# First stage of a decoder kernel: the causal mask copied by ScalarE, the sums of absolutes on ScalarE, and one transfer of the maxima

## The chip, the cores and the metric

The kernel runs on one core of a Trainium2 chip. The metric is the device time of one execution in microseconds. A core has TensorE (PE in the profile, its weight loads PEld), VectorE (DVE), ScalarE (ACT), GpSimd (POOL) and SyncE (SP), which here issues the transfers. Each engine runs its own list of instructions in the order in which they were written; between engines, semaphores are waited for.

## The reference

```python
x = x + _L0_xattn_ref(_layernorm(x), ctx_512, Wq, Wkv_expand, Wout)   # 16 heads of 32, causal
x = x + _L0_ffn_ref(_layernorm(x), Wg, W1, W2, W3, bias)              # 8 experts, the best 2
x = x + _L1_xattn_ref(_layernorm(x), ctx_512, ctx_512)                # 32 heads of 16
x = x + _L1_ffn_ref(_layernorm(x), gate_w, down_w, gate_norm_w, down_norm_w)
...
# first attention:
scores = jnp.einsum('bhqd,bhkd->bhqk', qh, kh) * inv_sqrt_d
scores = jnp.where(causal, scores, jnp.finfo(scores.dtype).min)
attn = jax.nn.softmax(scores, axis=-1)
...
# last feed-forward, for each of gate_w and down_w:
scale = 1.0 / jnp.clip(jnp.mean(jnp.abs(w)), 1e-05, None)
wq = jnp.clip(jnp.round(w * scale), -1, 1) / scale
```

`x` is (16, 128, 512): 16 blocks of 128 tokens. `gate_w` is 2816 x 512 and `down_w` 512 x 1408, all in float32. The means of the absolutes of these two are needed before they can be quantised.

## The kernel before

The kernel has three stages: the first attention with the routing (`layer0_attention`), the experts (`experts`), and the last attention and feed-forward (`layer1`). The change is in the first stage alone.

The first stage takes one block of 128 tokens at a time, in a software pipeline. Each engine has a loop over rounds i = 0 to 22 (`ROUNDS = B + 7`), and in each round a list of steps, written out by hand; `run(step, i - 3)` runs a step for block i-3 if there is such a block. That list is the engine's order, and nothing is reordered. For block b the main chain is as follows.

- Round b to b+2: VectorE takes the statistics of x (`stats_1`), GpSimd the inverse deviation, VectorE writes the normed x (`normed_1`, in round b+1). TensorE transposes it into bank T (`x_turn`), ScalarE copies it out (`x_in`); TensorE makes values, queries and keys in bank F, and ScalarE copies each out (`values_in`, `queries_in`, `keys_in`).
- Round b+3: TensorE's `scores` fills the four banks of S, 128 keys by 4 x 512 (16 heads of 128 queries). It first writes the mask into each bank with a matmul of an identity and `mask4` (four of these), then adds 16 matmuls of keys by queries. VectorE takes the maxima over the keys (`maxima`, in its own loop's round b+2), TensorE transposes them into T (`maxima_t`), VectorE reduces them (`lowest`) into `low`. SP moves `low` (64 partitions) to four rows of `lowrow` in four transfers (`lows`), TensorE subtracts them from the scores (`less`), and ScalarE takes the exponentials of all of S (`exps`, 128x2048).
- Round b+4: TensorE sums the exponentials (`sums`) and multiplies with the values (`outputs`); VectorE inverts and scales (`inverses`, `outputs_in`). Round b+5: TensorE projects (`project`), VectorE adds the residual, and the routing of the block follows.

Beside this, TensorE transposes a part of the experts' weights in each round from 6 on (`turn_w`, with k = 0, 1, 2, called W0, W1 and W2 in the text), and ScalarE copies it out (`w_in`). In rounds up to 3 TensorE runs three matmuls into bank N after each step (`warm_up`). Also in each round, SP loads a sixteenth of `gate_w` and of `down_w` into `absn` (`abs_load`, 704 and 352 elements a partition), and VectorE sums their absolutes in two instructions (`abs_sum`, block i-2 in its round i, after `outputs_in`).

Bank T is shared by W1's transpose, the ranks, `x_turn`, `maxima_t`, `x2_turn` and the routing, in that order; `free` makes a step wait until the user ahead of it in that order has been read. For `maxima_t` that is `x_in`, by its semaphore `xT_in`. S is written again once `exps` of the block before is done.

Of the kernel before, what the change touches and what calls it, by code (L numbers as in the profile page):

```python
# [5 lines left out]
P = 128  # L6
ALU = mybir.AluOpType
ACT = mybir.ActivationFunctionType
AX = mybir.AxisListType
# [37 lines left out]
def need(eng, sem, value, alone=False):  # L47

    if isinstance(value, int) and value <= 0:
        return
    eng.wait_ge(sem, value)
    if alone and not isinstance(value, int):
        eng.nop(nofuse=True)
# [89 lines left out]
def layer0_attention(nc, m, x, ctx, Wq, Wkv, Wout, Wg, W1, W2, W3, bias, gate_w, down_w, rows_in, table):  # L145
# [10 lines left out]
    with ExitStack() as stack:  # L156
# [3 lines left out]
        def sem(name):  # L160
            return m["sem"]("a_" + name)
# [4 lines left out]
        def bank(name, n=1):  # L166
# [72 lines left out]
            sem(k) for k in ("k_done", "kT_in", "v_done", "V_in", "q_done", "qT_in"))  # L239
        s_done, max_done, max_t, low_done, less_done, exp_done = (  # L240
            sem(k) for k in ("s_done", "max_done", "max_t", "low_done", "less_done", "exp_done"))
        low_in = sem("low_in")
        sum_done, inv_done, pv_done, OT_in, y_done, x2_done = (
            sem(k) for k in ("sum_done", "inv_done", "pv_done", "OT_in", "y_done", "x2_done"))
        stats2, rs2_done, xn2_done, x2T_t, x2T_in = (
# [48 lines left out]
        def run(step, b, *args):  # L294
            if 0 <= b < B:
                step(b, *args)
# [7 lines left out]
        @block.sync  # L304
        def _(sp):
            sp.dma_start(X[:, 0:2, :], x[0:2].rearrange("b p d -> p b d")).then_inc(ld_x[0], 16)
            sp.dma_start(pre[:, 0:HC, :], Wq.rearrange("(t p) n -> p t n", p=P)).then_inc(ld_wq, 16)
            sp.dma_start(prec[:, 0:4, :], ctx[0:4].rearrange("b p d -> p b d")).then_inc(ld_ctx[0], 16)
            sp.dma_start(prekv, Wkv.rearrange("(t p) n -> p t n", p=P)).then_inc(ld_wkv, 16)
            sp.dma_start(pre[:, HC:2 * HC, :], Wout.rearrange("(t p) n -> p t n", p=P)).then_inc(ld_w, 16)  # L310
            sp.dma_start(preg, Wg).then_inc(ld_w, 16)
            sp.dma_start(brow[:], bias.rearrange("(a n) -> a n", a=1).broadcast_to([P, E])).then_inc(ld_w, 16)
            sp.dma_start(prec[:, 4:B, :], ctx[4:B].rearrange("b p d -> p b d")).then_inc(ld_ctx[1], 16)
            sp.dma_start(X[:, 2:B, :], x[2:B].rearrange("b p d -> p b d")).then_inc(ld_x[1], 16)
            sp.wait_ge(zeroed, 1)
            sp.dma_start(table.rearrange("(p a) c -> p (a c)", p=P), zero).then_inc(filled, 16)

            def load(b):

                e, rows_w = b // 2, slice(b % 2 * P, (b % 2 + 1) * P)  # L320
                for k in range(3):
                    need(sp, w_t[k], b)
                sp.dma_start(wn[:, 0, :], W1[e][rows_w, :]).then_inc(ld_stage, 16)
                sp.dma_start(wn[:, 1, :], W3[e][rows_w, :]).then_inc(ld_stage, 16)
                sp.dma_start(wn[:, 2, :].rearrange("p (t n) -> p t n", n=P),
                             W2[e][:, rows_w].rearrange("(t p) n -> p t n", p=P)).then_inc(ld_stage, 16)

            def abs_load(b):
                need(sp, abs_done, b)
                gf = gate_w.rearrange("(p a) b -> p (a b)", p=P)  # L330
                df = down_w.rearrange("(p a) b -> p (a b)", p=P)
                sp.dma_start(absn[:, 0:GATE_ABS], gf[:, b * GATE_ABS:(b + 1) * GATE_ABS]).then_inc(ld_abs, 16)
                sp.dma_start(absn[:, GATE_ABS:], df[:, b * DOWN_ABS:(b + 1) * DOWN_ABS]).then_inc(ld_abs, 16)

            def lows(b):
                sp.wait_ge(low_done, b + 1)
                need(sp, less_done, b)
                for g in range(HG):
                    sp.dma_start(lowrow[HD0 * g:HD0 * g + 1, :].rearrange("o (n q) -> o n q", q=HD0),
                                 low[16 * g:16 * g + 16, :]).then_inc(low_in, 16)  # L340

            def rows(b):
                sp.wait_ge(xn2_done, b + 1)
                sp.dma_start(rows_in[b * P:(b + 1) * P, :], xn2[:]).then_inc(rows_out, 16)

            for i in range(-0, ROUNDS):
                run(rows, i - 5)
                run(lows, i - 3)
                run(load, i - 5)
                run(abs_load, i - 1)  # L350
            sp.wait_ge(filled, 16)
            sp.wait_ge(rows_out, 16 * B)
# [78 lines left out]
        def _(pe):  # L431
# [53 lines left out]
            def scores(b):  # L485

                p = b % 2
                pe.wait_ge(qT_in, b + 1)
                pe.wait_ge(kT_in, b + 1)
                free(pe, "S", "S", b)  # L490
                for g in range(HG):
                    pe.matmul(S[:, g * 512:(g + 1) * 512], identb[:], mask4[:].rearrange("p a b -> p (a b)"),
                              start=True, stop=False)
                for c in range(HC):
                    for g in range(HG):
                        r = HD0 * g
                        last = pe.matmul(S[:, g * 512 + c * P:g * 512 + (c + 1) * P], kT[r:r + HD0, p, c, :],  # L497
                                         qT[r:r + HD0, p, c, :], start=False, stop=c == HC - 1, tile_position=(r, 0))
                last.then_inc(s_done, 1)

            def maxima_t(b):
# [3 lines left out]

            def less(b):

                pe.wait_ge(low_in, 64 * (b + 1))
                for g in range(HG):
                    r = HD0 * g  # L510
                    last = pe.matmul(S[:, g * 512:(g + 1) * 512], ones[r:r + 1, :], lowrow[r:r + 1, :],
                                     start=False, stop=True, skip_group_check=True, tile_position=(r, 0))
                last.then_inc(less_done, 1)
# [88 lines left out]
        def _(act):  # L602
# [32 lines left out]
            def queries_in(b):  # L635
                act.wait_ge(q_done, b + 1)
                need(act, s_done, b - 1)
                act.copy(qT[:, b % 2], chunked(F)).then_inc(qT_in, 1)

            def exps(b):  # L640
                act.wait_ge(less_done, b + 1)
                need(act, pv_done, b)
                need(act, sum_done, b)
                act.activation(PT.rearrange("p g n -> p (g n)"), S[:], ACT.Exp, scale=SCALE).then_inc(exp_done, 1)
# [6 lines left out]
            def odds(b):  # L651
                act.wait_ge(r_done, b + 1)
                need(act, odds_read, b)
                act.activation(ex[:], T[:, 0:E], ACT.Exp, scale=-1.0).then_inc(odds_done, 1)

            def rank_in(b):
                act.wait_ge(rank_done, b + 1)
# [15 lines left out]
            for i in range(ROUNDS):  # L673
                run(rank_in, i - 6)
                run(w_in, i - 6, 0)
                run(x_in, i - 2)
                run(values_in, i - 2)
                run(x2_in, i - 5)
                run(queries_in, i - 2)
                run(odds, i - 5)  # L680
                run(keys_in, i - 2)
                run(exps, i - 3)
                run(w_in, i - 5, 1)
                run(w_in, i - 5, 2)

        @block.vector
        def _(dve):
# [34 lines left out]
            def lowest(b):  # L722
                n = HG * HC * QB
                dve.wait_ge(max_t, b + 1)
                need(dve, low_in, 64 * b)
                dve.tensor_reduce(low[0:n, :], T[0:n, 0:P].rearrange("p (a q) -> p q a", a=QB), AX.X, ALU.max,
                                  negate=True).then_inc(low_done, 1)

# [70 lines left out]
                dve.tensor_reduce(rowf[:], row[:], AX.X, ALU.add).then_inc(row_done, 1)  # L799
                dve.wait_ge(row_done, b + 1)  # L800

            def abs_sum(b):
                dve.wait_ge(ld_abs, 32 * (b + 1))
                step.mark(dve.tensor_reduce(m["absum"][:, 0, b:b + 1], absn[:, 0:GATE_ABS], AX.X, ALU.add,
                                            apply_absolute_value=True))
                dve.tensor_reduce(m["absum"][:, 1, b:b + 1], absn[:, GATE_ABS:], AX.X, ALU.add,
                                  apply_absolute_value=True).then_inc(abs_done, 1)
                dve.wait_ge(abs_done, b + 1)

            for i in range(ROUNDS):  # L810
                run(normed_2, i - 5)
                run(lowest, i - 3)
                run(inverses, i - 4)
                run(normed_1, i - 1)
                run(outputs_in, i - 4)
                run(abs_sum, i - 2)
                run(places, i - 6)
                run(stats_1, i)
                run(first_pick, i - 5)
                run(second_pick, i - 5)  # L820
                run(residual, i - 4)
                run(stats_2, i - 4)
                run(maxima, i - 2)
# [5 lines left out]
                return t[:, None, :].broadcast_to([P, SLOT_TILES, E])  # L829

            dve.wait_ge(dve_steps, step.n)
            dve.tensor_reduce(asum[:], m["absum"][:], AX.X, ALU.add).then_inc(asum_done, 1)
            dve.wait_ge(cnt_done, 1)
            step.then(dve.tensor_copy(cnt[:, 0:E], S[:, 1024:1024 + E]))
# [926 lines left out]
```

## Time and profile before

| what | us |
|---|---|
| median of 3 runs | 953.87 |
| lowest and highest | 953.16, 956.62 |
| the profiled execution, its own time | 948.02 |
| its span in the trace | 946.2 |
| TensorE busy | 845.9 |
| VectorE busy | 590.0 |
| ScalarE busy | 422.2 |

The span runs from the first to the last instruction of the trace, and all times within the kernel are counted from its start. A row of the timeline gives start, length, engine, line, operation, output and inputs, how many instructions it merges, and in brackets how long the engine sat idle before it and what ended that. The names carry a prefix of their stage, `a_` for the first. `R` stands for a large tile of which several of the first stage's are parts, `PT`, `OT`, `x2T`, `low` and the weights among them. Of TensorE's matmuls a few lack a record.

### The profile page before, as it was taken

Reading aid. Unit: us, or ns where it says so; the run is one execution under the profiler, and the core shown is the slowest. Engines: PE = TensorE matmul, PEld = TensorE weight load, DVE = VectorE, ACT = ScalarE, POOL = GpSimd, SP = SyncE. Lnnn points to the kernel's source line nnn. Section 1 sums busy time; section 2 is a strip of 40 time slices with the busy share of each in tenths; the row PEclk is TensorE's granted clock in tenths of the full one; section 3 lists DMA queues with packets and bytes.
Section 4 is the critical chain, followed back from the end, with each engine's and each line's share of the span. In section 5 each row is a group of like instructions: output and inputs, shape, how many; then the busy total and the mean of one; then the engine's idle time right before and its main releaser. Section 6 shows DMA issues by size and latency. Waiting matters only on the chain. (4 is left out here: it accounts for less than half of the span.)

```text
span 946.2 us, 16689 instructions
## 1 busy us (share of the span) xinstructions
PE 845.9 (89%) x5396; PEld 461.6 (49%) x5444; DVE 590.0 (62%) x1306; ACT 422.2 (45%) x642; POOL 339.4 (36%) x517
## 2 busy tenths in 40 slices
PE   5999999999999729999999999368889999999985
PEld 5566676666665414555545554222334444444442
DVE  1478788878878532444344332434699999898882
ACT  4223334333333212233323222323578887888873
POOL 1001212212222221111111110442479888776673
PEclk9999999999999859999999999756899999999998
DMA  9213223223222223444464431440213132110000
GB/s 323 87 63 98 77 77 121 70 80 115 80 80 80 68 67 101 133 117 131 133 178 133 129 103 61 128 71 12 36 24 58 35 58 47 24 36 14 24 23 34
DMA packets 63556, 78.73 MB, mean 83 GB/s; under 512 B 16168, under 2 KB 35240, under 8 KB 63472
## 3 DMA queue, kind: packets, MB, share of 16 engines
q1 hardware_dynamic: 54976, 59.01, 19.9%
q0 software_dynamic: 8496, 18.65, 9.2%
q8 instruction: 47, 0.77, 0.4%
q14 instruction: 37, 0.30, 0.1%
HBM read 58.45 MB, written 18.79 MB: 82 GB/s over the span
## 5 line engine op out<-in xcount | busy, mean ns | idle before, releaser
L992 PE MATMUL e_H<-W13T,e_xT 128*128 x312 | 142.2, 599 | 0.0
L965 POOL DMA_INDIRECT e_xg<-rows_in,e_ids x39 | 38.5, 988 | 193.3 <-PE e_X L985 155.8
L1606 DVE TRANSPOSE_TENSOR_REDUCE c_part<-c_S 128x64 f32<-128x2048 f32 x32 | 74.0, 2313 | 40.4 <-PE c_S L1361 40.4
L1069 DVE SCALAR_TENSOR_TENSOR e_g<-e_H,e_ids,e_sg 128x256 f32<-128x256 f32 x39 | 18.9, 484 | 120.4 <-ACT e_sg L1028 117.9
L992 PEld LDWEIGHTS e_H<-W13T,e_xT 128*128 128x128 f32 x312 | 56.9, 192 | 57.5 <-issue 57.4
L1006 PE MATMUL e_Y<-W2T,e_gT 128*128 x156 | 75.3, 605 | 1.9 <-DVE e_y L1074 1.4
L540 PE MATMUL a_F<-R 128*128 128x512 f32 x128 | 63.8, 645 | 1.9 <-DVE R L738 1.9
L1313 POOL TENSOR_TENSOR c_hg<-c_h,c_g 128x512 f32<-128x512 f32 (+1 forms) x48 | 62.4, 1300 | 8.6 <-DVE c_h L1672 8.4
L1510 ACT ACTIVATE c_PT<-c_S 128x2048 f32<-128x2048 f32 x32 | 60.2, 1882 | 11.7 <-PE c_S L1372 11.3
L1028 ACT ACTIVATE e_sg<-e_H 128x256 f32<-128x256 f32 x39 | 15.0, 384 | 112.2 <-PE e_H L992 112.2
L732 DVE RECIPROCAL a_inv<-a_N 128x512 f32<-128x512 f32 x16 | 53.7, 3358 | 12.1 <-PE a_N L521 12.1
L481 PE MATMUL a_F<-a_xT,R 128*128 128x128 f32 x512 | 60.0, 275 | 0.1
L481 PEld LDWEIGHTS a_F<-a_xT,R 128*128 128x128 f32 x512 | 58.5, 192 | 1.6 <-issue 1.4
L1074 DVE COPY e_y<-e_Y 128x512 f32<-128x512 f32 x39 | 27.0, 692 | 44.1 <-PE e_Y L1006 44.1
L1361 PE MATMUL c_S<-c_qT,c_kT 16*128 16x512 f32 x256 | 42.8, 742 | 12.3 <-ACT c_PT L1510 10.0
L418 POOL COPY row_in<-a_rowf 128x2 f32<-128x2 f32 x16 | 3.0, 188 | 134.0 <-DVE a_rowf L799 134.0
L718 DVE TRANSPOSE_TENSOR_REDUCE R<-a_S 128x64 f32<-128x2048 f32 x16 | 37.0, 2315 | 17.3 <-PE a_S L497 17.3
L1427 PE MATMUL c_G<-R,c_xqT 128*128 128x512 bf16 (+1 forms) x179 | 43.4, 360 | 4.6 <-DVE c_ga L1663 2.7
L1436 PE MATMUL c_U<-R,c_xqT 128*128 128x512 bf16 (+1 forms) x177 | 42.8, 360 | 4.7 <-ACT c_xqT L1533 1.9
L1445 PE MATMUL c_U<-R,c_hT 128*128 128x512 bf16 x175 | 44.0, 392 | 0.1
L540 PEld LDWEIGHTS a_F<-R 128*128 128x128 f32 x128 | 24.7, 203 | 39.5 <-issue 36.3
L1372 PE MATMUL c_S<-c_qT,c_kT 17*128 17x512 f32 x256 | 38.5, 672 | 5.5 <-DVE c_part L1606 3.3
(232 smaller groups left out, 1756.3 us busy)
## 6 DMA issues: line engine op xcount, KB each, us to landing
a_wn<-in_L_ffn_W SPq DMA_DIRECT2D x48, 256.0 KB, 3.1
slots_out<-e_y SPq DMA_DIRECT2D x39, 256.0 KB, 3.3
a_absn<-in_L_ffn_gate_w SPq DMA_DIRECT2D x16, 352.0 KB, 3.0
e_wst<-in_L_ffn_gate_w SPq DMA_DIRECT2D x22, 256.0 KB, 3.0
rows_in<-a_xn SPq DMA_DIRECT2D x16, 256.0 KB, 2.0
out<-CTX SPq DMA_DIRECT2D x16, 256.0 KB, 2.0
X<-in_x SPq DMA_DIRECT2D x1, 3584.0 KB, 17.0
a_absn<-in_L_ffn_down_w SPq DMA_DIRECT2D x16, 176.0 KB, 3.2
```

What stands on the lines that cost most here:

```text
L481: last = pe.matmul(F[:, g * P:(g + 1) * P], WqT[:, c, g * P:(g + 1) * P], xT[:, c, :], start=(c == 0), stop=(c == HC - 1))
L540: last = pe.matmul(F[:], OT[:, c, :], WoutT[:, c, :], start=(c == 0), stop=(c == HC - 1))
L732: dve.reciprocal(inv[:], N[:]).then_inc(inv_done, 1)
L992: last = pe.matmul(HB[1 - p][:], xT[:, 1 - p, c, :], at(W13T, e, c), start=(c == 0), stop=(c == HC - 1))
L1006: last = pe.matmul(YB[p][:], gT[:, c, :], at(W2T, e, c), start=(c == 0), stop=(c == FC - 1))
L1313: pool.tensor_tensor(hg[:, b % 2, lo:lo + size], h[:, b % 2, lo:lo + size], g2[:, lo:lo + size], ALU.mult).then_inc(hg_done[n], 1)
L1361: last = pe.matmul(S[:, g * 512:(g + 1) * 512], kT[r:r + HD1, b, s, :], qT[r:r + HD1, p, s, :], start=True, stop=True, tile_position=(r, 0))
L1427: last = pe.matmul(GB[:, 0:size], xqT[:, b % 2, c, :], gateT[:, c, lo:lo + size], start=(c == 0), stop=(c == HC - 1))
L1436: last = pe.matmul(UB[:, 0:size], xqT[:, b % 2, c, :], gateT[:, c, INTER + lo:INTER + lo + size], start=(c == 0), stop=(c == HC - 1))
L1445: last = pe.matmul(UB[:], hT[:, b % 2, c, :], downT[:, c, :], start=(c == 0), stop=(c == IC - 1))
L1510: act.activation(PT[:, s, :], S[:], ACT.Exp, scale=SCALE).then_inc(exp_done[s], 1)
L1606: dve.tensor_reduce(part[:, b % 2, :, s, :], S[:].rearrange("p (g n q) -> p g n q", g=4, q=SLOT), AX.X, ALU.max, apply_transpose=True).the ...
```

## The change

Three edits, in the first stage, with every engine's list of steps otherwise kept.

1. The mask. For b = 0 the four mask matmuls stay. For b above 0 they are gone; ScalarE copies `mask4` into all four banks of S in one instruction (`masks`, 128x2048), behind the exponentials of the block before, and `scores` waits for it. ScalarE's list has it right behind `exps` and ahead of W1's and W2's copies.
2. The sums of absolutes. `abs_sum` goes from VectorE to ScalarE, as two activations with an accumulator, each raising `abs_done`. On ScalarE it stands behind W0's copy and ahead of `x_in`.
3. The maxima. The four transfers of `low` become one.

```diff
@@ SP
             def abs_load(b):
-                need(sp, abs_done, b)
+                need(sp, abs_done, 2 * b)
...
-                for g in range(HG):
-                    sp.dma_start(lowrow[HD0 * g:HD0 * g + 1, :].rearrange("o (n q) -> o n q", q=HD0),
-                                 low[16 * g:16 * g + 16, :]).then_inc(low_in, 16)
+                sp.dma_start(lowrow[0:P:HD0, :].rearrange("g (n q) -> g n q", q=HD0), low[0:HG * HC * QB, :]
+                             ).then_inc(low_in, 16)
@@ TensorE, scores
                 free(pe, "S", "S", b)
-                for g in range(HG):
-                    pe.matmul(S[:, g * 512:(g + 1) * 512], identb[:], mask4[:].rearrange("p a b -> p (a b)"),
-                              start=True, stop=False)
+                if b:
+                    pe.wait_ge(mask_in, b)
+                else:
+                    for g in range(HG):
+                        pe.matmul(S[:, g * 512:(g + 1) * 512], identb[:], mask4[:].rearrange("p a b -> p (a b)"),
+                                  start=True, stop=True)
@@ TensorE, less
-                pe.wait_ge(low_in, 64 * (b + 1))
+                pe.wait_ge(low_in, 16 * (b + 1))
@@ ScalarE
+            def masks(b):
+                if b == 0:
+                    return
+                act.wait_ge(exp_done, b)
+                act.copy(S[:].rearrange("p (g n) -> p g n", g=HG),
+                         mask4[:].rearrange("p a b -> p (a b)")[:, None, :].broadcast_to([P, HG, H])).then_inc(mask_in, 1)
...
+            def abs_sum(b):
+                act.wait_ge(ld_abs, 32 * (b + 1))
+                act.activation(absn[:, 0:GATE_ABS], absn[:, 0:GATE_ABS], ACT.Abs, accum_out=m["absum"][:, 0, b:b + 1]
+                               ).then_inc(abs_done, 1)
+                act.activation(absn[:, GATE_ABS:], absn[:, GATE_ABS:], ACT.Abs, accum_out=m["absum"][:, 1, b:b + 1]
+                               ).then_inc(abs_done, 1)
@@ ScalarE, its list of steps
                 run(w_in, i - 6, 0)
+                run(abs_sum, i - 2)
                 run(x_in, i - 2)
                 run(values_in, i - 2)
...
                 run(exps, i - 3)
+                run(masks, i - 2)
                 run(w_in, i - 5, 1)
@@ VectorE
-            def abs_sum(b):
-                dve.wait_ge(ld_abs, 32 * (b + 1))
-                step.mark(dve.tensor_reduce(m["absum"][:, 0, b:b + 1], absn[:, 0:GATE_ABS], AX.X, ALU.add,
-                                            apply_absolute_value=True))
-                dve.tensor_reduce(m["absum"][:, 1, b:b + 1], absn[:, GATE_ABS:], AX.X, ALU.add,
-                                  apply_absolute_value=True).then_inc(abs_done, 1)
-                dve.wait_ge(abs_done, b + 1)
...
                 run(outputs_in, i - 4)
-                run(abs_sum, i - 2)
                 run(places, i - 6)
```

The score matmuls also pass `skip_group_check=True`, VectorE's `lowest` waits for 16 instead of 64 of `low_in` for each block, and VectorE waits for all of `abs_done` before it adds up the sums at the end of the stage.

## Rows read from the trace of the kernel before

**Rows 1.** The page: busy time, share of the span, instructions.

```profile
PE 845.9 (89%) x5396; PEld 461.6 (49%) x5444; DVE 590.0 (62%) x1306; ACT 422.2 (45%) x642; POOL 339.4 (36%) x517
```

**Rows 2.** Windows: length, busy PE, PEld, DVE, ACT, POOL, granted clock, DMA share, GB/s.

```profile
150.00:175.00 25.00, 24.47 (x254) 16.63 (x249) 18.82 (x40) 9.48 (x17) 6.09 (x15) 1.00 0.25 76
```

**Rows 3.** Timeline of one full round.

```profile
162.70 3.70 PE L540 MATMUL a_F<-R 128*128 128x512 f32 x8
162.83 1.88 ACT L644 ACTIVATE R<-a_S 128x2048 f32<-128x2048 f32 x1 [0.52 <-PE a_S L511]
...
166.89 0.81 PE L492 MATMUL a_S<-a_mask,identb 128*128 128x512 bf16 x3
...
167.63 1.17 PE L497 MATMUL a_S<-a_qT,a_kT 32*128 32x128 f32 x32
...
171.06 0.59 ACT L666 COPY W13T<-a_F 128x512 f32<-128x512 f32 x1 [0.98 <-PE a_F L441]
...
171.54 0.59 ACT L623 COPY a_xT<-a_T 128x512 f32<-128x512 f32 x1
...
172.66 0.27 PE L504 MATMUL a_T<-ident,R 128*64 128x128 f32 x1
...
173.28 3.34 SPq L339 DMA_DIRECT2D a_lowrow<-R  x4
...
179.85 1.14 PE L511 MATMUL a_S<-a_lowrow,ones 1*128 1x512 f32 x8
...
180.92 1.55 PE L540 MATMUL a_F<-R 128*128 128x512 f32 x3
```

**Rows 4.** Timeline of round 2 and the start of round 3.

```profile
18.57 0.59 ACT L623 COPY a_xT<-a_T 128x512 f32<-128x512 f32 x1 [0.75 <-PE a_T L441]
...
20.07 0.59 ACT L633 COPY a_V<-a_F 128x512 f32<-128x512 f32 x1 [0.92 <-PE a_F L474]
...
20.80 3.81 PE L481 MATMUL a_F<-a_xT,R 128*128 128x128 f32 x32
...
28.05 0.89 DVE L804 TENSOR_REDUCE absum<-a_absn 128x1 f32<-128x704 f32 x1 [8.86 <-DMA a_absn<-in_L_ffn_down_w]
```

**Rows 5.** Timeline of rounds 3 to 5.

```profile
32.56 0.11 PEld L504 LDWEIGHTS a_T<-ident,R 128*64 128x64 f32 x1 [0.37 <-DVE R L718]
...
40.70 1.88 ACT L644 ACTIVATE R<-a_S 128x2048 f32<-128x2048 f32 x1 [1.16 <-PE a_S L511]
...
42.72 1.02 PE L492 MATMUL a_S<-a_mask,identb 128*128 128x512 bf16 x4 [1.33 <-ACT R L644]
...
43.67 1.17 PE L497 MATMUL a_S<-a_qT,a_kT 32*128 32x128 f32 x32
...
55.32 1.88 ACT L644 ACTIVATE R<-a_S 128x2048 f32<-128x2048 f32 x1 [0.52 <-PE a_S L511]
...
59.68 1.17 PE L497 MATMUL a_S<-a_qT,a_kT 32*128 32x128 f32 x32
```

**Rows 6.** ScalarE's groups, whole span: busy us, mean ns, idle before.

```profile
L1548 ACT ACTIVATE c_junk<-c_h 128x1408 bf16<-128x1408 f32 x16 | 22.1, 1379 | 0.0
...
L1548 ACT ACTIVATION_READ_ACCUMULATOR c_junk<-c_h 128x1 f32 x16 | 3.1, 193 | 0.0
...
L615 ACT ACT_TABLE_LOAD x1 | 1.3, 1283 | 0.8 <-PEq L1748 0.8
```

**Rows 7.** Windows by granted clock, and TensorE's timeline behind a long gap.

```profile
303.80:310.62 6.82, 6.82 (x15) 2.52 (x8) 4.24 (x23) 1.88 (x1) 2.59 (x5) 0.50 0.33 111
331.10:358.40 27.30, 8.88 (x30) 5.92 (x31) 7.49 (x39) 4.39 (x8) 7.26 (x10) 0.50 0.26 72
...
351.34 1.12 PE L985 MATMUL e_X<-ident,e_xg 128*128 128x128 f32 x4 [13.53 <-DMA e_xg<-rows_in,e_ids]
```

**Rows 8.** Timeline of the tail, round 18.

```profile
303.21 1.57 PE L511 MATMUL a_S<-a_lowrow,ones 1*128 1x512 f32 x8 [0.72 <-DMA a_lowrow<-R]
...
304.71 0.50 PEld L540 LDWEIGHTS a_F<-R 128*128 128x128 f32 x2 [1.19 <-DVE R L738]
```

More of the change, by code:

```diff
@@ L241, in layer0_attention @@
             sem(k) for k in ("s_done", "max_done", "max_t", "low_done", "less_done", "exp_done"))
-        low_in = sem("low_in")
+        low_in, mask_in = sem("low_in"), sem("mask_in")
         sum_done, inv_done, pv_done, OT_in, y_done, x2_done = (
@@ L497, in scores @@
                         last = pe.matmul(S[:, g * 512 + c * P:g * 512 + (c + 1) * P], kT[r:r + HD0, p, c, :],
-                                         qT[r:r + HD0, p, c, :], start=False, stop=c == HC - 1, tile_position=(r, 0))
+                                         qT[r:r + HD0, p, c, :], start=False, stop=c == HC - 1, skip_group_check=True,
+                                         tile_position=(r, 0))
                 last.then_inc(s_done, 1)
@@ L724, in lowest @@
                 dve.wait_ge(max_t, b + 1)
-                need(dve, low_in, 64 * b)
+                need(dve, low_in, 16 * b)
                 dve.tensor_reduce(low[0:n, :], T[0:n, 0:P].rearrange("p (a q) -> p q a", a=QB), AX.X, ALU.max,
@@ L831, in _ @@
             dve.wait_ge(dve_steps, step.n)
+            dve.wait_ge(abs_done, 2 * B)
             dve.tensor_reduce(asum[:], m["absum"][:], AX.X, ALU.add).then_inc(asum_done, 1)
```

## The prediction

> **What bounds the kernel now.** I read the page first. TensorE is busy for 89% of the span [rows 1]. A busy share over the whole span says little of one stage, so next I took the stretches of 25 us. In the first stage, from 150 to 175 us, TensorE is busy for 24.47 of 25 us at the full granted clock, VectorE for 18.82 and ScalarE for 9.48 [rows 2]. TensorE sets the pace there, and in its written order: what it doesn't issue is gained, what it waits for is lost. The timeline then gives one round: the projection starts at 162.70 and again at 180.92, so a round lasts 18.22 us [rows 3]. There are 16 blocks, in rounds 0 to 22; `scores(b)` runs in round b+3, `x_turn(b)` and `values(b)` in round b+2. Last I read the start by its waits. VectorE sat idle for 8.86 us until 28.05, for the first part of the weights whose absolutes it sums [rows 4]. Nothing on TensorE hung on that wait.
>
> **The masks leave TensorE.** Where TensorE begins the masks at 42.72, the scores follow at 43.67: the four mask matmuls take 0.95 us [rows 5]. In a full round the masks (three of the four have a record) end where the scores start, at 167.63 [rows 3]. Without them the scores could start at 166.68.
>
> The mask copy writes 128x2048 f32 on ScalarE. No row of before shows ScalarE writing these banks, so I take the exponentials over the same banks and as many elements, 1.88 us [rows 3]. They start at 162.83 and end at 164.71; instructions of ScalarE follow each other some 0.1 us before the end of the one before (a copy of 0.59 us at 171.06, the next at 171.54 [rows 3]). So the copy runs from 164.61 to 166.49. TensorE takes its result 0.14 us later, as it took the exponentials' at 42.72 after their end at 42.58 [rows 5]: 166.63. That is 0.05 us before the scores are due. The copy is hidden, but with next to no room, by the projection and one transposition. The weight copies queued behind it on ScalarE begin at 166.87 anyway, when their transposition is done.
>
> For b = 3 to 15, 13 rounds: 13 x 0.95 = 12.35 us gained. For b = 0 nothing changes. For b = 1 there is no projection yet. The exponentials end at 42.58, the copy at 44.36, the scores start at 44.50 and not at 43.67: 0.83 lost. For b = 2 the exponentials start at 55.32, the copy ends at 58.98, the scores start at 59.12 and not 59.68: 0.56 gained [rows 5]. The lower bound of the copy is free, since it is hidden; for the upper one I take the margin by which a slower ScalarE form could exceed its nearest row, estimated at 0.22 us (0.17 past the cover, 2.2 us over 13 rounds).
>
> The Trainium skill (ScalarE: Activation LUTs, "Step-by-step: what each stage is for") says that ScalarE reaches PSUM faster than SBUF. By it the copy would be no slower than the row and the upper bound empty; no row of before shows such a write.
>
> **The sums of absolutes on ScalarE, each round.** They leave VectorE, which has idle time, so that gains TensorE nothing. On ScalarE they stand ahead of `x_in`. Their cost: the squares with an accumulator take 1.379 us for 1408 elements, and a read of the accumulator follows each, 0.193 us [rows 6]. ScalarE's slope, from 0.59 us for 512 and 1.88 for 2048 [rows 3], is 0.84 ns an element, so 704 elements take 0.79 us and 352 take 0.49. With two reads that is 1.66 us, less two overlaps of 0.11: 1.45 us. Bounds: 1.27 if the reads hide too, 1.66 if nothing overlaps.
>
> Before, W0's copy starts at 171.06, `x_in` at 171.54, and bank T is free at 172.13 for `maxima_t` at 172.66 [rows 3]. With masks gone all this is 0.95 earlier: W0's copy at 170.11, the sums from 170.59, `x_in` from 172.04 to 172.63, and `maxima_t`, which must find `xT_in` done, at 172.74 where it was due at 171.71. TensorE waits 1.03 us, and its later steps (sums of the exponentials, `x2_turn`, queries) are behind it in order. VectorE's `lowest` and the reciprocal are late by the same and have room. The sums stand directly ahead of `x_in` when ScalarE also has W0 to copy, in rounds 6 to 17: 12 x 1.03 = 12.36 us lost (10.2 to 14.9 by the bounds). In rounds 3 to 5 ScalarE has been idle and does them before the transposition is ready.
>
> The Trainium skill (ScalarE: Activation LUTs, "Rules for kernel authors") puts adds on VectorE and not ScalarE. That rule speaks against this move; taken alone it would leave these sums where they were and this term at nothing.
>
> **The same sums, at the start.** In round 2 ScalarE now has `abs_sum(0)` ahead of `x_in(0)`, which ran at 18.57. Its data land at 28.05 [rows 4]; the transfer's issue and everything ahead of it in SP's queue are unchanged. So: sums from 28.05, `x_in` from 29.50, the values' copy 0.48 later, from 29.98 to 30.57. Before, that copy ended at 20.66 and the queries started at 20.80 [rows 4]; now at 30.71. TensorE stands for nearly all of it: 9.91 us lost. `values_in`, `queries_in`, `keys_in` and the first scores are queued behind it. Nothing at the start hides it, as TensorE's rounds 2 and 3 were bound by its own warm-ups and copies. One wait of 0.37 us goes: `maxima_t(0)` waited at 32.56 for VectorE, which came from its late sums [rows 5].
>
> **The clock.** TensorE idle for 13.53 us before 351.34 had its granted clock at 0.50 (1.2 GHz) until 358.40, 7 us after it had resumed; between 303.80 and 310.62, also 0.50, it was busy for all of 6.82 us, half of which, 3.4, is loss [rows 7]. A standstill of some 10 us should bring the same. Bounds 0 and 3.4 us; I take 2.0, since part of the slow time will be waits.
>
> **One transfer of maxima.** Its issues start at 173.28, and their reader `less` starts at 179.85 [rows 3], 6.6 us later: hidden whether it lands sooner or later by a few us. It relieves SP, for whom nobody waits. In round 18 TensorE waited 0.72 us for these transfers, but the projection behind waited 1.19 us for VectorE [rows 8]; the first wait would pass into the second. Nothing.
>
> **The sum.** +9.91 +2.0 -0.37 +0.83 -0.56 -12.35 +12.36 = +11.8 us. On the profiled execution's own 948.02 that is 959.8. The runs' median is 953.87, 5.85 above it; the forecast, compared with that median, is 965.7.
>
> **The rivals.**
>
> Forecast, chance 0.70: as worked out. Its own range is 961.5 (no clock loss, 1.27 us of sums) to 971.8 (3.4 of clock, 1.66 of sums, the copy over its cover).
>
> Mask copy late, 0.10. A write into the scores' banks costs 0.42 us more than the exponentials, 2.30 us. The cover of 0.05 is used up, and 13 x 0.37 = 4.8 us more: 970.5. For it: no such row. Against it: 512 and 2048 elements fit one line whatever the function.
>
> The round's sums lie in ScalarE's idle time, 0.06. ScalarE is idle for over half the stage [rows 2]. Then 12.36 goes: 953.3. Against it: that idle time lies elsewhere, not between W0's copy and `x_in`.
>
> The start costs nothing, 0.05. If the weights landed by 18.5, 9.91 and 2.0 go: 953.8. Against it: 28.05 stands in the row.
>
> Faster, 0.04. One mechanism for both places: ScalarE's queue is so far ahead that `x_in` never finds the sums in its way. The masks' -12.45 alone would remain: 941.4. It decides once the sums cost `x_in` less than 0.85 us in a round and land before `x_turn(0)`.
>
> Table switches, 0.02. One load of ScalarE's table takes 1.28 us [rows 6]. If Abs needed its own, each block would pay one ahead of the sums and one ahead of the exponentials, 12 x 1.28 + 13 x 1.23 = 31 us: 997. The Trainium skill (ScalarE: Activation LUTs, "Table sets: the hidden batching unit") lists abs in every set, which would rule this out; no row of before has Abs.
>
> Other, 0.03, taken as slower.
>
> **How the numbers follow.** About 0.5%, 4.8 us, is what a measurement can tell from no change. Slower: 0.70 + 0.10 + 0.02 + 0.03 = 0.85. Same: 0.06 + 0.05 = 0.11. Faster: 0.04. The range 959 to 973 holds the forecast and the late mask copy, 0.80, with some us for the runs' own spread (953.16 to 956.62).
>
> **What would show it.** In the new trace: (1) ScalarE idle to about 28 us, its first sum there, the queries at about 30.7, a granted clock of 0.5 around it. (2) Scores in a full round directly behind W1's transposition, no mask matmul past b = 0, and a mask copy of about 1.9 us ending just ahead. (3) A wait of `maxima_t` for `x_in`'s copy, about 1 us, in rounds 6 to 17, and a round of 18.2 to 18.4 us. (4) The tail and the later stages unchanged in length. I am wrong if the queries start before 28, or if a round lasts under 17.9 us or over 18.7.

## The result and the profile after

The changed kernel takes 962.05 us (median of 6 runs, 957.99 to 964.72) against 953.51 us for the kernel before (6 runs, 946.99 to 956.62). The ratio is 1.0088, with a 95% interval of 1.0061 to 1.0115: slower by 8.4 us, between 5.8 and 11.0. The forecast was slower by 11.8. Its time of 965.7 and range of 959 to 973 are for a median of 953.87, now 953.51.

The changed kernel's profiled execution took 962.48 us, with a span of 959.3. The page's engines (busy time, share, instructions), which answer to [rows 1]:

```profile
PE 848.4 (88%) x5384; PEld 463.1 (48%) x5384; DVE 568.4 (59%) x1274; ACT 469.4 (49%) x721; POOL 338.5 (35%) x517
```

VectorE gave up 21.6 us of work and ScalarE took on 47.2. TensorE's busy time rose by 2.5 us though it has 60 matmuls fewer to do; its mean granted clock over the execution was 0.934 against 0.946, and at a lower clock the same matmuls last longer. Only where TensorE waits tells the rest.

The timeline of rounds 2 and 3, which answers to [rows 4]:

```profile
25.05 0.69 DVE L722 BATCH_NORM_STATS2 a_st<-X 128x6 f32<-128x512 f32 x1 [5.80 <-DMA X<-in_x]
...
26.77 0.79 ACT L669 ACTIVATE a_absn<-a_absn 128x704 f32<-128x704 f32 x1 [8.89 <-DMA a_absn<-in_L_ffn_down_w]
27.47 0.19 ACT L669 ACTIVATION_READ_ACCUMULATOR a_absn<-a_absn 128x1 f32 x1
27.56 0.48 ACT L671 ACTIVATE a_absn<-a_absn 128x352 f32<-128x352 f32 x1
27.94 0.19 ACT L671 ACTIVATION_READ_ACCUMULATOR a_absn<-a_absn 128x1 f32 x1
28.04 0.56 ACT L626 COPY a_xT<-a_T 128x512 f32<-128x512 f32 x1
...
28.50 0.58 ACT L636 COPY a_V<-a_F 128x512 f32<-128x512 f32 x1
...
29.23 5.68 PE L480 MATMUL a_F<-a_xT,R 128*128 128x128 f32 x32 [8.49 <-ACT a_V L636]
...
38.46 1.17 PE L499 MATMUL a_S<-a_qT,a_kT 32*128 32x128 f32 x32
```

ScalarE's wait for the weights took VectorE's place, with the same 8.9 us, but TensorE stands behind it: its own wait is 8.49 us. The first queries start at 29.23, 8.43 later than before, and take 5.68 us instead of 3.81, as the clock is at its lower level. The first scores at 38.46 are 10.30 behind.

The windows over the two slow stretches at the start, with the columns of [rows 2]:

```profile
22.90:33.10 10.20, 3.87 (x18) 3.90 (x19) 0.88 (x2) 2.31 (x6) 0.79 (x2) 0.50 0.51 176
53.60:60.40 6.80, 5.56 (x69) 4.46 (x70) 2.32 (x1) 2.91 (x6) 0.00 (x0) 0.50 0.00 0
```

The second stretch I had not forecast. The timeline of round 4, which answers to [rows 5]:

```profile
50.92 1.88 ACT L655 ACTIVATE R<-a_S 128x2048 f32<-128x2048 f32 x1 [1.16 <-PE a_S L514]
52.83 1.87 ACT L648 CAST a_S<-a_mask 128x2048 f32<-128x2048 bf16 x1
...
54.84 2.09 PE L499 MATMUL a_S<-a_qT,a_kT 32*128 32x128 f32 x32 [3.23 <-ACT a_S L648]
...
60.91 0.27 PE L507 MATMUL a_T<-ident,R 128*64 128x128 f32 x1
...
72.83 1.17 PE L499 MATMUL a_S<-a_qT,a_kT 32*128 32x128 f32 x32 [0.36 <-ACT a_S L648]
```

TensorE waits 3.23 us for the exponentials and the copy together, and what follows runs at the lower clock: the scores take 2.09 us instead of 1.17, and `maxima_t` comes 6.07 us after the scores' start (60.91 less 54.84). In the kernel before it came 3.62 us after them (47.29 less 43.67, [rows 5]):

```profile
47.29 0.30 PE L504 MATMUL a_T<-ident,R 128*64 128x128 f32 x1
```

The timeline of a full round, which answers to [rows 3]:

```profile
176.00 1.88 ACT L655 ACTIVATE R<-a_S 128x2048 f32<-128x2048 f32 x1 [0.52 <-PE a_S L514]
...
177.91 1.87 ACT L648 CAST a_S<-a_mask 128x2048 f32<-128x2048 bf16 x1
...
179.40 0.60 PE L440 MATMUL a_T<-ident,a_wn 128*128 128x128 f32 x4
...
179.93 1.17 PE L499 MATMUL a_S<-a_qT,a_kT 32*128 32x128 f32 x32
...
183.99 1.13 PE L473 MATMUL a_F<-R,CTX 128*128 128x512 f32 x2 [0.24 <-ACT W13T L684]
...
185.10 0.57 ACT L626 COPY a_xT<-a_T 128x512 f32<-128x512 f32 x1
...
185.81 0.27 PE L507 MATMUL a_T<-ident,R 128*64 128x128 f32 x1 [0.70 <-ACT a_xT L626]
```

The kernel before's rows of the same places, beside [rows 3]:

```profile
166.23 0.60 PE L441 MATMUL a_T<-ident,a_wn 128*128 128x128 f32 x4
...
171.70 1.12 PE L474 MATMUL a_F<-R,CTX 128*128 128x512 f32 x2 [0.24 <-ACT W13T L666]
```

From W1's transposition to the scores it is now 0.53 us; before it was 1.40 (166.23 to 167.63): 0.87 gained. From the values' matmuls to `maxima_t` it is now 1.82; before it was 0.96 (171.70 to 172.66): 0.86 lost, by the wait for `x_in`. So two rounds' routing matmuls are as far apart as before:

```profile
172.86 0.96 PE L555 MATMUL a_T<-a_WgT,R 128*128 128x8 f32 x8
191.08 0.96 PE L555 MATMUL a_T<-a_WgT,R 128*128 128x8 f32 x8
```

18.22 us, to the hundredth the kernel before's round. That two edits should cancel so exactly could also mean that something else holds the round at 18.22. This is what the first experiments had to tell apart.

### The profile page after: what moved, and what is told of

It reads as the page before. It is cut to its first block and busy times, and to the rows that moved or that the text cites. A ratio compares the mean times of both kernels' runs of the same rounds, so it can differ in the third digit from the quotient of the medians.

```text
span 959.3 us, 16617 instructions
## 1 busy us (share of the span) xinstructions
PE 848.4 (88%) x5384; PEld 463.1 (48%) x5384; DVE 568.4 (59%) x1274; ACT 469.4 (49%) x721; POOL 338.5 (35%) x517
## 5 line engine op out<-in xcount | busy, mean ns | idle before, releaser
L1439 PE MATMUL c_G<-R,c_xqT 128*128 128x512 bf16 (+1 forms) x192 | 46.8, 367 | 2.6 <-DVE c_ga L1675 2.6
L1448 PE MATMUL c_U<-R,c_xqT 128*128 128x512 bf16 (+1 forms) x192 | 46.7, 366 | 2.6 <-ACT c_xqT L1545 1.4
```

The costliest lines, as they stand in the source:

```text
L1439: last = pe.matmul(GB[:, 0:size], xqT[:, b % 2, c, :], gateT[:, c, lo:lo + size], start=(c == 0), stop=(c == HC - 1))
L1448: last = pe.matmul(UB[:, 0:size], xqT[:, b % 2, c, :], gateT[:, c, INTER + lo:INTER + lo + size], start=(c == 0), stop=(c == HC - 1))
```

## The experiments

Each was timed in 5 rounds against the kernel before on the same chip, except the last two, which ran once, with a profile. All differences are by the ratios to the kernel before, since not all ran on one chip; they can differ by up to 2 us from differences of the medians, which the intervals cover.

**The masks alone.** The sums of absolutes stay on VectorE, and there are four transfers of maxima.

```diff
+                if b:
+                    pe.wait_ge(mask_in, b)
...
                 run(exps, i - 3)
+                run(masks, i - 2)
```

> The mask copy alone: sums of absolutes back on VectorE, four transfers of maxima. Theory (each round's order on TensorE sets its pace): the scores start 0.87 us earlier in a full round, as the changed kernel's trace has it (1.40 us from W1's transposition to the scores before, 0.53 after), so a round of 17.35 us, 13 x 0.87 = 11.3 us gained, less 0.8 and a fall of the clock of some 2.5 us for b = 1, plus 0.6 for b = 2: about -8.5 us against the kernel before. Rival (a round is held at 18.22 us by something else, since both kernels' rounds last just that): rounds stay 18.22, about +3 us.

943.22 us, ratio 0.9906 (0.987 to 0.9942), 9.0 us under before. Its timeline:

```profile
140.92 0.96 PE L556 MATMUL a_T<-a_WgT,R 128*128 128x8 f32 x8
...
147.45 0.60 PE L441 MATMUL a_T<-ident,a_wn 128*128 128x128 f32 x4
...
147.98 1.17 PE L500 MATMUL a_S<-a_qT,a_kT 32*128 32x128 f32 x32
...
158.28 0.96 PE L556 MATMUL a_T<-a_WgT,R 128*128 128x8 f32 x8
```

A round lasts 17.36 us. The rival, a round held at 18.22 by something else and a time some 3 us over before, falls, and the expected -8.5 us was met.

**The sums of absolutes alone.** Masks and transfers are as before. The sums leave VectorE as in the change itself, which the lines below leave out.

```diff
...
                 run(w_in, i - 6, 0)
+                run(abs_sum, i - 2)
                 run(x_in, i - 2)
```

> The sums of absolutes on ScalarE alone; masks on TensorE and four transfers as before. Theory: 8.4 us at the start plus 1.9 of slow clock, and x_in late in rounds 6 to 17, 12 x 0.87 = 10.4: about +20 us, a round of 19.1 us. Rival (rounds held at 18.22 by something else): about +10 us, a round of 18.22.

975.31 us, ratio 1.0238 (1.0195 to 1.0281), 22.7 us over before. Its timeline, and two of its windows (length, busy PE, PEld, DVE, ACT, POOL, granted clock, DMA share, GB/s):

```profile
81.64 0.96 PE L552 MATMUL a_T<-a_WgT,R 128*128 128x8 f32 x8
100.72 0.96 PE L552 MATMUL a_T<-a_WgT,R 128*128 128x8 f32 x8
...
103.72 5.40 PE L540 MATMUL a_F<-R 128*128 128x512 f32 x8
```

```profile
100.00:104.10 4.10, 4.10 (x33) 3.13 (x33) 3.72 (x16) 1.59 (x4) 1.57 (x3) 1.00 0.83 267
104.10:107.60 3.50, 3.50 (x5) 1.35 (x4) 1.96 (x12) 1.63 (x1) 1.16 (x2) 0.51 0.19 67
```

A round lasts 19.08 us, 0.86 more than before. So 0.87 gained and 0.86 lost are two separate terms, and their cancelling is chance. The expected +20 us lies within the interval (18.6 to 26.8), the rival's +10 does not. The windows show something else: the clock fell while TensorE was busy throughout, and the projection took 5.40 us instead of 3.70. In this trace it fell so from 66.6, 104.2 and 124.7 us, which makes a round 1.7 us longer each time, and once more from 53.0 us, behind the masks of b = 1. That last place matters below: it is the changed kernel's second slow stretch, with no mask copy to wait for.

**The sums a round later, in the same place.**

```diff
-                run(abs_load, i - 1)
+                run(abs_load, i - 2)
...
-                run(abs_sum, i - 2)
+                run(abs_sum, i - 3)
                 run(x_in, i - 2)
```

> The changed kernel with each sum of absolutes and its load one round later, in the same place of ScalarE's list. Theory: the start's standstill goes (8.4 + 1.9 us), the wait of maxima_t for x_in in each round stays, a round of 18.22: about 10 us under the changed kernel, -1 to -2 us against the kernel before. Rival (a start that late is made up later, or would be lost anyway to the first loads): within 3 us of the changed kernel.

950.28 us, ratio 0.9983 (0.9961 to 1.0005): 1.6 us under before, and so 10.0 under the changed kernel (1.0088 less 0.9983, of 953.5). The start is thus the whole of the loss, and the rival (within 3 us of the changed kernel) falls. In its trace TensorE's waits for `x_in` remain, 8.4 us in 12 times, a round lasts 18.22 us, and the wait at the start is gone (the queries start at 20.80 again).

**The sums in ScalarE's idle time.** As the last, but between `x2_in` and `queries_in`.

```diff
-                run(abs_sum, i - 3)
                 run(x_in, i - 2)
                 run(values_in, i - 2)
                 run(x2_in, i - 5)
+                run(abs_sum, i - 3)
                 run(queries_in, i - 2)
```

> As the one before, and the sums between x2_in and queries_in, where ScalarE waits 2.99 us for TensorE. Theory: neither start nor round pays for the sums; what is left is the mask copy's gain, a round of 17.35 us: about -8.5 us against the kernel before. Rival (ScalarE's load itself, not its place, costs): a round above 18 us, no gain on the kernel before.

941.86 us, ratio 0.9904 (0.9872 to 0.9937), 9.1 us under before, and equal to the masks alone. Its timeline:

```profile
154.19 0.58 ACT L660 COPY R<-a_T 128x512 f32<-128x512 f32 x1 [1.11 <-PE a_T L440]
154.68 0.79 ACT L669 ACTIVATE a_absn<-a_absn 128x704 f32<-128x704 f32 x1
...
155.85 0.19 ACT L671 ACTIVATION_READ_ACCUMULATOR a_absn<-a_absn 128x1 f32 x1
157.77 0.58 ACT L641 COPY a_qT<-a_F 128x512 f32<-128x512 f32 x1 [1.73 <-PE a_F L480]
```

The same instructions, done in a wait that was there anyway: 1.73 us of it are still left. In the changed kernel's trace that wait was 2.99 us:

```profile
173.06 0.58 ACT L641 COPY a_qT<-a_F 128x512 f32<-128x512 f32 x1 [2.99 <-PE a_F L480]
```

A round lasts 17.36 us, as with the masks alone, and the rival (a round above 18 us) falls. It is the place and not the load.

**The mask from b = 2.** As the last, with b = 1's mask on TensorE too.

```diff
-                if b:
-                    pe.wait_ge(mask_in, b)
+                if b > 1:
+                    pe.wait_ge(mask_in, b - 1)
@@ ScalarE, masks
-                if b == 0:
+                if b < 2:
```

> The version with the sums in ScalarE's idle time, with b = 1's mask on TensorE too, as b = 0's. Theory (the 3.23 us for which TensorE waits for the first mask copy bring the clock down behind it): the wait goes, 0.8 us, and the slow stretch that follows it, some 2.5 us: 3.3 us under that version, about -12 us against the kernel before. Rival (the clock falls there anyway, as it does at other places of a busy TensorE): the 0.8 us alone.

941.19 us, ratio 0.9885 (0.9854 to 0.9916): 11.0 us under before and 1.8 under the last version, with intervals of 3 us each way. By time the expected 3.3 us can't be told from the rival's 0.8. The trace shows the fall of the clock later but not gone, from a window in which TensorE was busy throughout:

```profile
51.00:55.40 4.40, 3.73 (x31) 2.65 (x30) 2.94 (x5) 1.17 (x2) 0.00 (x0) 1.00 0.29 108
55.60:58.80 3.20, 3.20 (x4) 1.15 (x4) 0.00 (x0) 3.17 (x2) 0.00 (x0) 0.50 0.00 0
```

It lasts 3.4 us, in the projection that starts at 55.37. In the version with b = 1's copy the fall behind the wait is from 44.9 and also lasts 3.4 us; in the five other traces with that copy it lasts 6.8. The rival is at least half right: the wait brings a fall forward and mostly doubles it, but one comes without it too.

**The same with the sums back on VectorE** and one transfer of maxima.

```diff
@@ SP
-                run(abs_load, i - 2)
+                run(abs_load, i - 1)
@@ ScalarE
-                run(abs_sum, i - 3)
                 run(queries_in, i - 2)
@@ VectorE
                 run(outputs_in, i - 4)
+                run(abs_sum, i - 2)
...
```

> As the one before, but the sums of absolutes on VectorE at their old place; one transfer of maxima. Theory: where the sums stand costs nothing either way, so the same as the version with the sums in ScalarE's idle time and the mask from b = 2, within 0.3%: about -12 us against the kernel before. Rival (VectorE relieved of the sums helps): 1.4 us a round more, some 15 us.

942.42 us, ratio 0.9895 (0.9861 to 0.9928), the same as the last within the intervals. A round lasts 17.36 us in either. The rival's 15 us more did not come: VectorE relieved of the sums helps nobody, since TensorE sets the pace in both.

**The changed kernel, kept busy at the start.**

```diff
+                if i == 2:
+                    warm_up(N, 38)
                 go(queries, i - 2)
```

> The changed kernel with 38 more warm-up matmuls on TensorE ahead of the first queries, where it stands idle for 8.5 us. Theory: the granted clock stays at 1.0 through the first queries, and 1.9 us of their slow run go; the standstill's 8.4 us stay: about 2 us under the changed kernel. Rival (the fall of the clock is not from the standstill): no change, or a later start by the warm-ups' own time.

963.91 us, ratio 1.0112 (1.0078 to 1.0146): 2.3 us over the changed kernel, not 2 under it, with intervals of 3 us each way. By time the 2 us were not found. The timeline says why:

```profile
28.21 0.79 ACT L671 ACTIVATE a_absn<-a_absn 128x704 f32<-128x704 f32 x1 [10.23 <-DMA a_absn<-in_L_ffn_down_w]
...
30.67 3.81 PE L480 MATMUL a_F<-a_xT,R 128*128 128x128 f32 x32 [1.63 <-ACT a_V L638]
...
38.03 1.17 PE L499 MATMUL a_S<-a_qT,a_kT 32*128 32x128 f32 x32
```

The queries ran at full clock, 3.81 us, and the granted clock was 1.00 from 15 to 50 us, so the fall was from the standstill: in the three traces that have it without the warm-ups (both of the changed kernel, and the sums alone) the clock fell. But the weights landed 1.44 us later than in the changed kernel's trace (28.21 against 26.77), and the first scores, at 38.03, are ahead by just 0.43. The later landing may not be chance. In the three traces just named the sums begin at 26.76 to 26.96; with TensorE kept busy they begin at 28.21, and in the five traces with the sums on VectorE, where TensorE doesn't stand still, at 27.96 to 28.31. What delays the transfer is open. So the experiment shows the mechanism of the clock, and leaves its price to the row: 5.68 less 3.81, 1.87 us.

**One transfer alone.**

```diff
-                for g in range(HG):
-                    sp.dma_start(lowrow[HD0 * g:HD0 * g + 1, :]..., low[16 * g:16 * g + 16, :]).then_inc(low_in, 16)
+                sp.dma_start(lowrow[0:P:HD0, :]..., low[0:HG * HC * QB, :]).then_inc(low_in, 16)
```

> The kernel before with the one transfer of maxima alone. Theory: hidden, no change within 0.3%; the wait of less in round 18 (0.72 us) goes and the projection behind it waits that much longer. Rival: SP's shorter list brings the weights and rows sooner and gains some us.

951.57 us, ratio 0.9992 (0.9968 to 1.0016): no change. Its tail, which answers to [rows 8]:

```profile
304.28 1.14 PE L510 MATMUL a_S<-a_lowrow,ones 1*128 1x512 f32 x8
...
306.23 0.19 PEld L539 LDWEIGHTS a_F<-R 128*128 128x128 f32 x1 [1.64 <-DVE R L737]
```

The wait for the transfer (0.72 us) is gone, and the projection's wait for VectorE is 1.64 instead of 1.19. The rival, some us by a shorter list of SP, did not come.

**Both kernels, profiled once more.** The two first profiled executions are 13.1 us apart in span, and the medians 8.5.

> The kernel before, unchanged, profiled once more. Theory: its first profiled execution (948.02 us) was one with less slow clock than most; this one lies nearer 953 us, and the expert stage's first matmul, then at 351.34, starts some 2 to 4 us later, by slow stretches at other places, with rounds of 18.22 us else. Rival: the first stage is the same each time and the spread is in the later stages: 351.3 again.

952.17 us, and the experts' first matmul at 355.29:

```profile
355.29 1.12 PE L985 MATMUL e_X<-ident,e_xg 128*128 128x128 f32 x4 [13.65 <-DMA e_xg<-rows_in,e_ids]
```

Here the clock fell at 55.6 and again at 110.2, for 3.4 us each and 1.7 us of time each, and the first stage is 3.95 us longer with the same code and the same rounds of 18.22 us elsewhere.

> The changed kernel, unchanged, profiled once more. Theory: a standstill of 8 to 10 us at the start with the clock at 0.50 behind it, a second fall around 54 us, and the expert stage's first matmul at 360 to 365 us (363.39 the first time), so 9 to 12 us behind the kernel before. Rival: the second fall was chance, and it starts under 361.

965.12 us, and the experts' first matmul at 365.38:

```profile
365.38 1.11 PE L997 MATMUL e_X<-ident,e_xg 128*128 128x128 f32 x4 [13.66 <-DMA e_xg<-rows_in,e_ids]
```

TensorE's standstill at the start (8.38 us) and both slow stretches are there again (from 25.7 and from 53.0, 6.8 us each), and one more at 121.3. This pair is 10.1 us apart in the first stage. The second fall was not mere chance: in all six traces with b = 1's mask copied the clock is low behind that wait, from 53.0, 53.6 and 53.9 where the start is late and from 42.9, 43.2 and 44.9 where it isn't, for 6.8 us in five of them and 3.4 in one. Nor is it the copy's alone. Of the six traces without that copy, one (the sums alone, with the same late start) has a fall of 3.4 us at the same 53.0, two have one at 55.5 and 55.6, two at 71.4 and 72.0, and only the first trace of the kernel before has none.

## Why the prediction was right

The likeliest case, the start's standstill with rounds that come out even, is what happened. The first pair of traces gives each term, by the differences of TensorE's start times. The last of them, beside [rows 7]:

```profile
363.39 1.12 PE L997 MATMUL e_X<-ident,e_xg 128*128 128x128 f32 x4 [13.76 <-DMA e_xg<-rows_in,e_ids]
```

| term | forecast | measured |
|---|---|---|
| start: first queries, 20.80 to 29.23 | +9.91 | +8.43 |
| slow clock behind it | +2.0 | +1.87 |
| `maxima_t(0)` no longer behind VectorE | -0.37 | -0.05 |
| b = 1's mask copy | +0.83 | +0.92 |
| slow clock behind that | none | +2.45 |
| b = 2 | -0.56 | -0.47 |
| rest of the stage | +0.01 | -1.10 |
| sum, to the experts' first matmul (351.34 to 363.39) | +11.8 | +12.05 |

That 11.8 and 12.05 lie so close is luck. The start was forecast 1.48 us too high and the rest 1.11 too high, and a fall of the clock that was not forecast, 2.45, fills the gap.

The rest of the forecast is -12.35 for 13 rounds without masks and +12.36 for 12 late `x_in`. By the measured 0.87 and 0.86 these are -11.3 and +10.3, which gives 1.0 of the 1.10: the thirteenth round has the gain and no loss. Beyond the first stage the changed kernel is 1.05 us longer in this pair and 1.7 in the second, where I had forecast no difference; neither was followed up.

The start came in lower for two reasons. The weights landed at 26.77 and not 28.05, though nothing ahead of them in SP's queue had changed; they landed early in just the three traces in which TensorE stood still (see the kernel kept busy at the start). And the pair of sums took 1.27 us and not 1.45, since the next instruction starts 0.1 us before the end of a read of the accumulator as well: the lower bound was the right value. The 0.37 us that I took off for `maxima_t(0)` was misread. [rows 5] has it on the row of a weight load (PEld), which overlaps TensorE's matmuls. The matmuls themselves leave no gap there in the kernel before's trace: two warm-ups run from 32.09 to 32.68, and `maxima_t`'s own row starts at 32.56. Only 0.05 us went.

```profile
32.09 0.59 PE L437 MATMUL a_N<-a_mask,identb 128*128 128x512 bf16 x2
```

The round's two terms were both too large, by 0.08 and 0.17 us. The masks were worth 0.87 us, not 0.95: the mask copy starts after the exponentials' end (177.91 against 177.88), not 0.1 before, since it waits for their semaphore. So it ends at 179.78, and the scores follow at 179.93. The forecast cover of 0.05 us was in truth a delay of some 0.08. The copy's own price, 1.87 us against 1.88 for the exponentials, was right; the margin of 0.22 us for a slower form had no row behind it, and none was seen. By the Trainium skill (ScalarE: Activation LUTs, "Step-by-step: what each stage is for") a write to PSUM is the faster one. The copy took 1.870 us on average and the exponentials 1.877, which is all that this case has beside it, and the two differ in function and input type as well. The late `x_in` cost 0.86, not 1.03, by the shorter sums. The forecast's own range, 961.5 to 971.8, leaves out what the bounds of the sums do at the start, 0.2 us each way.

The step that failed is in the mask part: "For b = 1 there is no projection yet ... 0.83 lost." I worked out the wait's length and not what the clock does behind a wait of 3.23 us, though I had priced just that for the start. The fall cost 2.45 us in the trace, more than the 0.92 that the wait added. Not all of it is the copy's: in the trace of the sums alone the fall at the same place, without a copy, stretched the way from the masks to `maxima_t` from 4.57 to 6.04 us, 1.47 more. The rival of the masks alone gave them -12.45 us without this fall, of which the misread 0.37 belongs to the sums; run alone they measured -9.0. With 0.87 a round and the fall of 2.45 their sum is -11.3 +0.9 +2.45 -0.5 = -8.4.

Why the runs differ by 8.4 us and not by 12 is only in part settled. The kernel before's first profile was of one of its faster executions (948.02 us), without a fall of the clock between 10 and 303 us. Its second (952.17) had two and a first stage 3.95 us longer, and 10.1 us were left between the kernels. The changed kernel's first profile, at 962.48 us, lies near its median of 962.05. So the terms were added up against a kernel before that was better than usual, and the forecast's shift by 5.85 us to the median kept that error. That the changed kernel has fewer such falls to come, having had its own early, would fit but wasn't tested.

The rivals: the one in which the sums lie in ScalarE's idle time was wrong for this place in the list and right for another, three steps later. The table switch did not occur. The late mask copy did not either, at 1.87 us; against it I had put that 512 and 2048 elements fit one line, which two points always do. The page that puts adds on VectorE (the Trainium skill, ScalarE: Activation LUTs, "Rules for kernel authors") gives as its reason a rate per element in bf16; these sums are of float32. Here the pair is no dearer, 1.27 us against VectorE's 0.88 and 0.51 on average in the trace of before, and where TensorE sets the pace neither price shows in the time: what counts is who waits behind it.

## What to carry to other kernels

On an engine with a fixed order, a step that waits for a transfer belongs where its data is sure to be there, above all in the first round: one first transfer that lands late held back the whole pipeline here, and moving the step a round later gave back 10.0 us. Put work that is moved to an idle engine into the idle time itself, by the row that shows it (2.99 us ahead of `queries_in`), and not ahead of an instruction that the bounding engine is about to wait for; the same two sums cost 0.86 us a round in one place and nothing in the other. Price a new wait of TensorE twice, by its length and by the slow clock that may follow it (here behind 3.23 us in six traces of six, though a shorter fall came in five of six without that wait), and keep the useful half of a bundle apart: the masks alone make this kernel 9 us faster.

## What the runs showed of the hardware that I had not expected

The granted clock also falls while TensorE is busy throughout. In the trace of the sums alone it was 0.51 from 104.1 to 107.6, with TensorE busy for 3.50 of 3.50 us there and for 4.10 of the 4.10 ahead of it, and a round grew by 1.7 us. Such single falls of 3.4 us stand in another round in nearly each trace (at 55.6 and 110.2 in one of the kernel before, at none in its other). Their place within a round does not vary: the twelve traces have 16 of them between 55 and 300 us, and all 16 begin within 0.6 us of the first matmul of a projection (128x512 in float32, eight of them) and make that projection 1.7 us longer. Two of them account for 3.4 of the 3.95 us between the first stages of the kernel before's two traces; its runs spread over some 10 us. Why the clock falls there is open.

ScalarE's read of an accumulator has a row of 0.19 us but puts off the next instruction by 0.1 us only.
